# A nearest-neighbour kernel: two gram products of the first batch computed as three one-pass products of split parts

## The diff under test

For the first batch, rows 0 and 1 of the wide parts are no longer fp32 products. ScalarE makes a shrunk high part of each tile as it loads, VectorE the negative rest and a mixed part; TensorE forms high times high and rest times rest in one PSUM part, mixed times mixed in another. ScalarE and GpSimd scale the first and subtract the norms, VectorE joins both into the keys. Row 2 and the second batch stay fp32. The key transposes of the first batch each stand one tile later. The second batch's spread stands behind the first of its four wide tiles and no longer behind the second, ScalarE copies it ahead of the `near` matrices, its seeds of the second batch come later, and one projection moves ahead of two key transposes.

```diff
+        xyz_hi = [p_hi[t // CT][:, t % CT, :] for t in range(DT)]
+        xyz_neg_lo = [p_neg_lo[t // CT][:, t % CT, :] for t in range(DT)]
+        xyz_mid = [p_mid[t // CT][:, t % CT, :] for t in range(DT)]
...
@@ GpSimd @@
+            for r in range(2):
+                columns = slice((r + 1) * P, N)
+                pool.wait_ge(norm_row_copied[0], 1)
+                pool.wait_ge(gram_up_ready, r + 1)
+                nc.gpsimd.tensor_tensor(gram_less[:, r, columns], gram_up[:, r, columns], norm_row[:, 0, columns],
+                                        ALU.subtract).then_inc(gram_less_ready, 1)
             first_p(0)
...
@@ ScalarE @@
+            for t in range(DT):
+                act.wait_ge(xyz_loaded[0][t], 16)
+                nc.scalar.mul(xyz_hi[t], xyz_sb[0][:, t, :], SHRINK / ROOT_UP).then_inc(xyz_hi_ready, 1)
             copy_norm_row(0)
+            for r in range(2):
+
+                columns = slice((r + 1) * P, N)
+                act.wait_ge(neg_half_norm_ready, 1)
+                act.wait_ge(right_main_done, r + 1)
+                nc.scalar.activation(gram_up[:, r, columns], right_ps[0][r], ACT.Identity, scale=UP * (1.0 + EPS),
+                                     bias=neg_half_norm[:, r:r + 1]).then_inc(gram_up_ready, 1)
             first_parts(0, 0)
...
             high(0)
+            high(1)
+            copy_norm_row(1)
             act.wait_ge(consts_ready, 3)
             make_near(0, 0)
-            high(1)
             make_near(0, 1)
-            copy_norm_row(1)
...
-            seed(1, 0)
-            seed(1, 1)
             copy_keyT(1, 2)
...
             make_near(1, 1)
+            seed(1, 0)
+            seed(1, 1)
             make_near(1, 2)
...
@@ VectorE @@
+            def split_xyz(t):
+                dve.wait_ge(xyz_hi_ready, t + 1)
+                nc.vector.scalar_tensor_tensor(
+                    out=xyz_neg_lo[t], in0=xyz_hi[t].bitcast(F32), scalar=ROOT_UP, in1=xyz_sb[0][:, t, :],
+                    op0=ALU.mult, op1=ALU.subtract).then_inc(xyz_neg_lo_ready, 1)
+
+            def mid_xyz(t):
+                dve.wait_ge(xyz_neg_lo_ready, t + 1)
+                nc.vector.scalar_tensor_tensor(
+                    out=xyz_mid[t], in0=xyz_hi[t].bitcast(F32), scalar=1.0 / ROOT_UP, in1=xyz_neg_lo[t].bitcast(F32),
+                    op0=ALU.mult, op1=ALU.add).then_inc(xyz_mid_ready, 1)
+
+            def wide_keys(r):
+                columns = slice((r + 1) * P, N)
+                dve.wait_ge(right_done[0], RIGHT_ORDER.index(r) + 1)
+                dve.wait_ge(gram_less_ready, r + 1)
+                nc.vector.scalar_tensor_tensor(
+                    out=keys[0][:, r, columns], in0=right_mid_ps[r], scalar=-UP, in1=gram_less[:, r, columns],
+                    op0=ALU.mult, op1=ALU.add).then_inc(keys_made[0], 1)
...
             nc.vector.memset(zeros[:, :], 0.0).then_inc(zeros_ready, 1)
+            for t in range(DT):
+                split_xyz(t)
+            mid_xyz(0)
             half_norms(0)
+            dve.wait_ge(half_norm_ready[0], NT)
+            nc.vector.tensor_scalar(out=neg_half_norm[:, :], in0=half_norm[:, 0, 0:2], scalar1=-1.0, scalar2=None,
+                                    op0=ALU.mult).then_inc(neg_half_norm_ready, 1)
+            for t in range(1, DT):
+                mid_xyz(t)
             diag_keys(0)
-            right_keys(0, 0)
+            wide_keys(0)
             nearest(0, 0)
-            right_keys(0, 1)
+            wide_keys(1)
             right_keys(0, 2)
...
@@ TensorE @@
+            def wide(out_ps, r, part, start=False):
+                return nc.tensor.matmul(out_ps, part[:, rows(r)], part[:, (r + 1) * P:N], start=start, stop=True,
+                                        skip_group_check=True)
...
-            for t in range(DT):
-                if t == 1:
+            for r in range(2):
+                for t in range(DT):
+                    pe.wait_ge(xyz_hi_ready, t + 1)
+                    wide(right_ps[0][r], r, xyz_hi[t], start=(r == 0 and t == 0))
+                if r == 0:
                     pe.wait_ge(consts_ready, 3)
                     spread_norms(0)
-                right(0, 0, t)
-            for t in range(DT):
-                right(0, 1, t)
-
-            pe.wait_ge(norm_row_copied[0], 1)
-            transpose_keys(0, 0)
+                for t in range(DT):
+                    pe.wait_ge(xyz_neg_lo_ready, t + 1)
+                    mm = wide(right_ps[0][r], r, xyz_neg_lo[t])
+                mm.then_inc(right_main_done, 1)
+            for r in range(2):
+                for t in range(DT):
+                    pe.wait_ge(xyz_mid_ready, t + 1)
+                    mm = wide(right_mid_ps[r], r, xyz_mid[t])
+                mm.then_inc(right_done[0], 1)
 
             for t in range(DT):
                 diag(1, t)
-                if t in (1, 2):
-                    transpose_keys(0, t)
+                if t >= 1:
+
+                    transpose_keys(0, t - 1)
...
             for t in range(DT):
-                if t == 2:
+                if t == 1:
                     spread_norms(1)
                 right(1, 0, t)
...
             first_project(0, 0, 0)
+            first_project(0, 0, 1)
 
             pe.wait_ge(keyT_copied[1], 1)
             transpose_keys(1, 1)
             transpose_keys(1, 2)
-            first_project(0, 0, 1)
```

More of the change, by code:

```diff
@@ L19 @@
 EPS = 2.0 ** -12
+ROOT_UP = 2.0 ** 6
 SHRINK = 1.0 - 2.0 ** -13
@@ L53, in graph_blocks_kernel @@
         on_diagonal = sb("on_diagonal", [P, B, NT, P], F32)
+        neg_half_norm = sb("neg_half_norm", [P, 2], F32)
         half_norm = sb("half_norm", [P, B, NT], F32)
@@ L77, in graph_blocks_kernel @@
         x_under = [sb(f"x_under{b}", [P, CT, N], F32) for b in range(B)]
+        xyz_hi = [p_hi[t // CT][:, t % CT, :] for t in range(DT)]
+        xyz_neg_lo = [p_neg_lo[t // CT][:, t % CT, :] for t in range(DT)]
+        xyz_mid = [p_mid[t // CT][:, t % CT, :] for t in range(DT)]
+        gram_up = sb("gram_up", [P, 2, N], F32)
+        gram_less = sb("gram_less", [P, 2, N], F32)
         main_up = [xyz_sb[b][:, 0:DT // 2, :].rearrange("q t (j c) -> q (t j) c", c=C) for b in range(B)]
@@ L95, in graph_blocks_kernel @@
         diag_ps = [bank[5], bank[2]]
-        right_ps = [[bank[6][:, 0:3 * P], bank[0][:, 0:2 * P], bank[1][:, 2 * P:3 * P]],
+        right_ps = [[bank[6][:, 0:3 * P], bank[0][:, 0:2 * P], bank[0][:, 3 * P:4 * P]],
                     [bank[3][:, 0:3 * P], bank[1][:, 0:2 * P], bank[0][:, 2 * P:3 * P]]]
+        right_mid_ps = [bank[7][:, 0:3 * P], bank[1][:, 2 * P:4 * P]]
         norm_row_ps = [bank[4], bank[7]]
@@ L113, in graph_blocks_kernel @@
         diag_done = sems("diag_done", B)
+        xyz_hi_ready = sem("xyz_hi_ready")
+        xyz_neg_lo_ready = sem("xyz_neg_lo_ready")
+        xyz_mid_ready = sem("xyz_mid_ready")
+        right_main_done = sem("right_main_done")
+        gram_up_ready = sem("gram_up_ready")
+        gram_less_ready = sem("gram_less_ready")
         half_norm_ready = sems("half_norm_ready", B)
+        neg_half_norm_ready = sem("neg_half_norm_ready")
         norm_row_done = sems("norm_row_done", B)
@@ L329, in _ @@
             high(0)
+            high(1)
+            copy_norm_row(1)
             act.wait_ge(consts_ready, 3)
             make_near(0, 0)
-            high(1)
             make_near(0, 1)
-            copy_norm_row(1)
             make_near(0, 2)
             ninth(1)
+            make_near(0, 3)
+            copy_keyT(1, 1)
             act.wait_ge(w_hi_ready, W_COUNT)
@@ L339, in _ @@
                 nc.scalar.mul(w_hi_eps[:, s, :, :], w_hi[:, s, :, :].bitcast(F32), EPS).then_inc(w_hi_eps_ready, 1)
-            make_near(0, 3)
-            copy_keyT(1, 1)
-            seed(1, 0)
-            seed(1, 1)
             copy_keyT(1, 2)
@@ L501, in right @@
                 mm = nc.tensor.matmul(right_ps[b][r], xyz_sb[b][:, t, rows(r)], xyz_sb[b][:, t, (r + 1) * P:N],
-                                      start=(b == 0 and r == 0 and t == 0), stop=(t == DT - 1), skip_group_check=True)
+                                      start=False, stop=(t == DT - 1),
+                                      skip_group_check=True)
                 if t == DT - 1:
                     mm.then_inc(right_done[b], 1)
+            def wide(out_ps, r, part, start=False):
+                return nc.tensor.matmul(out_ps, part[:, rows(r)], part[:, (r + 1) * P:N], start=start, stop=True,
+                                        skip_group_check=True)
             def spread_norms(b):
```

## The program it belongs to

```python
def _knn_indices(xyz, k):
    sq = jnp.sum(xyz * xyz, axis=1)
    d2 = sq[:, :, None] + sq[:, None, :] - 2.0 * jnp.einsum('bdn,bdm->bnm', xyz, xyz)
    _, idx = jax.lax.top_k(-d2, k)
    return idx
...
for i in range(NUM_BLOCKS):
    shortcut = points
    p = _lrelu(points)
    g = _group_point(p, idx_t)
    c = jnp.einsum('oi,bin->bon', w_center[i], p)
    gn = jnp.einsum('oi,bikn->bokn', w_neighbor[i], g)
    points = (c + gn.sum(axis=2)) / (K + 1.0) + shortcut
```

## Where the time went without the edit

| | |
|---|---|
| median of three runs | 134.75 us (134.39 to 135.04) |
| the profiled execution | 135.29 us |
| its span in the profile | 133.5 us |
| TensorE matmul busy | 129.3 us (97%) |
| VectorE busy | 92.4 us (69%) |
| ScalarE busy | 86.0 us (64%) |
| GpSimd busy | 50.6 us (38%) |
| granted TensorE clock | 1.00 |

### Profiler output for the unedited kernel

How to read it: one execution, slowest core, us unless ns; L and a number is a source line. 1 busy time by engine, 2 the same in 40 slices (tenths; PEclk the granted TensorE clock), 3 DMA queues, 4 the chain that set the end, 5 groups by cost and what they waited for, 6 DMA issues and landing times.

```text
span 133.5 us, 2173 instructions
## 1 busy us (share of the span) xinstructions
PE 129.3 (97%) x769; PEld 113.5 (85%) x769; DVE 92.4 (69%) x172; ACT 86.0 (64%) x156; POOL 50.6 (38%) x51
## 2 busy tenths in 40 slices
PE   6999999999999999999999999999999999999992
PEld 1997997788889988988898899889988998899881
DVE  0025987995557985798579767877787788769701
ACT  3008599997556866676767676766776677667640
POOL 2003653694075207611670257035603650374000
DMA  4996133133000000000000000000000000000044
GB/s 124 354 382 240 37 57 68 25 75 60 0 0 5 0 2 0 0 0 0 0 0 0 0 0 0 5 0 0 0 0 0 0 0 0 0 5 0 0 157 157
DMA packets 7318, 5.85 MB, mean 44 GB/s; under 512 B 4624, under 2 KB 5392, under 8 KB 7312
## 3 DMA queue, kind: packets, MB, share of 16 engines
q1 hardware_dynamic: 7312, 5.77, 14.1%
HBM read 3.67 MB, written 1.05 MB: 35 GB/s over the span
## 4 chain that ended last, share of the span: by engine, by line
PE 79%; DVE 0%; issue 0%; DVEq 0%
PE bank L604 37%; PE bank L532 20%; PE bank L539 10%; PE bank L592 5%; PE bank L524 5%; PE bank L615 1%; PE bank L518 0%; DVE x_sb L485 0%; DVEq L484 0%
## 5 line engine op out<-in xcount | busy, mean ns | idle before, releaser
L198 POOL TENSOR_TENSOR p_mid<-p_hi,p_neg_lo 128x512 fp32r<-128x512 f32 x28 | 36.2, 1295 | 52.5 <-DVE p_neg_lo L420 52.5
L604 PE MATMUL bank<-near,proj_hi 128*128 128x512 f32 x108 | 33.4, 390 | 0.0
L604 PE MATMUL bank<-near,proj_lo 128*128 128x512 f32 x108 | 33.3, 389 | 0.0
L420 DVE SCALAR_TENSOR_TENSOR p_neg_lo<-p_hi,p_up 128x512 fp32r<-128x512 f32 x28 | 19.4, 692 | 16.0 <-ACT p_hi L288 15.4
L288 ACT ACTIVATE p_hi<-p_up 128x512 fp32r<-128x512 f32 x28 | 17.7, 632 | 16.8 <-DVE p_up L413 16.8
L604 PEld LDWEIGHTS bank<-near,proj_lo 128*128 128x128 f32 x108 | 20.3, 188 | 4.3
L604 PEld LDWEIGHTS bank<-near,proj_hi 128*128 128x128 f32 x108 | 19.8, 188 | 3.7
L297 ACT CAST proj_hi<-xyz_sb 128x512 fp32r<-128x512 f32 x28 | 17.2, 620 | 8.7 <-DVE xyz_sb L428 8.7
L532 PE MATMUL bank<-w_neg_lo,p_neg_lo 128*128 128x256 f32 x112 | 21.4, 283 | 0.0
L532 PE MATMUL bank<-w_hi,p_hi 128*128 128x256 f32 x112 | 21.4, 283 | 0.0
L413 DVE SCALAR_TENSOR_TENSOR p_up<-bank,p_slope 128x512 f32<-128x512 f32 x28 | 19.2, 685 | 3.0 <-ACT p_slope L284 3.0
(11 more groups left out here) (51 smaller groups left out, 116.9 us busy)
## 6 DMA issues: line engine op xcount, KB each, us to landing
xyz_sb<-in_ctx_dram SPq DMA_DIRECT2D x8, 256.0 KB, 5.5
x_sb<-in_x_dram SPq DMA_DIRECT2D x2, 512.0 KB, 5.6
out_dram<-x_sb SPq DMA_DIRECT2D x3, 256.0 KB, 2.0
w_sb<-in_fside_BxSxS_dram SPq DMA_DIRECT2D x2, 256.0 KB, 6.3
out_dram<-x_sb SPq DMA_DIRECT2D x2, 128.0 KB, 1.7
markedT<-marked SPq DMA_TRANSPOSE x8, 2.4
```

Of the source, the lines that this page charges most:

```text
L198: nc.gpsimd.tensor_tensor(p_mid[b][:, t, :], p_hi[b][:, t, :].bitcast(F32), p_neg_lo[b][:, t, :].bitcast(F32), ALU.add).then_inc(p_mid_rea ...
L420: nc.vector.scalar_tensor_tensor(out=p_neg_lo[b][:, t, :], in0=p_hi[b][:, t, :].bitcast(F32), scalar=UP, in1=p_up[b][:, t, :], op0=ALU.mul ...
L604: mm = nc.tensor.matmul(points[b][o][:, :], part[:, m, rows(o)], near[b][:, m, :], start=False, stop=(h == 1 and part is proj_lo[b] and i ...
```

## Timing with the edit

Run time stayed within half a per cent, down by 0.4%.

| | median | against the kernel before, 95% interval |
|---|---|---|
| kernel before | 135.22 us (20 runs) | |
| changed kernel | 134.63 us (20 runs) | 0.996 [0.9941, 0.9979] |
| changed kernel, second set beside the experiments | 135.08 us (12 runs; before 135.16) | 0.9984 [0.9958, 1.0009] |

The first set says 0.2 to 0.6% faster. The second lies in the same direction and its interval takes in no change at all; the two intervals overlap from 0.9958 to 0.9979.

What follows compares the result with a forecast made beforehand. TensorE, busy for 97% of the span, was taken as the bound. Of 0.7 us freed most is given back; the hidden 0.29 us and a little of the rest make 0.4 us: 134.35 us, range 133.6 to 135.2.

Steps and rivals of the forecast that it cites:

- What the products save: First batch's wide products on TensorE: 4.3 us of fp32 matmuls replaced by 3.6 us of one-pass matmuls, freeing 0.7 us.
- The moved projection: A projection put ahead of the second transposes can hide the 0.29 us for which TensorE waits at 25.61.
- That most of the 0.7 us is given back, and a little of it remains,: TensorE reaches the second spread by about 19.0, waits until about 20.0; the hidden 0.29 us and a little remain.
- the second batch's half norms: On VectorE, nearly full until then: their start moves from 18.59 us before to near 19.1.
- the spread of the first batch's half norms: First spread on TensorE: half norms 0.6 us later, with about 0.4 us of waiting on TensorE.
- VectorE's first search for the eight largest keys: First top-8 search on VectorE, put about 0.5 us later, with the splits added to VectorE's work.

## Afterwards

### Why the prediction was right in its time and wrong in its parts

**The main cause.** The split products save TensorE 0.6 us and give it back in waits; the part of the change that is shown to bring time by itself is the one projection moved ahead of two of the second batch's key transposes, which fills a wait of TensorE for keys. Moved alone in the kernel before, it gave a ratio of 0.9956 [0.9926, 0.9985], as much as the whole change in its first set (0.996) and more than in its second (0.9984). All of the change without it gave 0.9988 [0.996, 1.0016]. How much this line brings inside the changed kernel is less sure. Timed side by side, the changed kernel took 135.08 us and the same kernel with that projection put back 135.04. From the start of the right parts of the gram to the end of the span, traces show 124.82 and 124.81 us for the changed kernel, 124.99 with the projection put back, 125.05 before and 124.46 with the projection alone.

**What the products save** was about right: forecast 0.7 us of TensorE, measured 0.63 and 0.61 in the two traces of the changed kernel (3.68 and 3.70 us for 4.31).

**The moved projection** was right in its mechanism and too small in size, and this is the term that was mis-sized. I took the 0.29 us for which the row of the transposes shows TensorE idle. From start to start the gap is 0.46 us, since the modelled end of the matmul ahead hides the rest; the traces show 0.53 us less up to the first mix with that line alone.

**That most of the 0.7 us is given back, and a little of it remains,** had the right place and the wrong remainder. In both traces of the changed kernel TensorE waits 0.71 us for the second batch's half norms ahead of the product that spreads them (forecast about 1.0). Ahead of the spread of the first batch's half norms it waits 0.33 us in one (forecast 0.4) and not at all in the other; there the spared wait came back in part, as 0.27 us in the first step behind the first mix. What is left of the products' saving is too small to be measured. The forecast's own times left nothing of it either: a spread that starts at 20.0 us, 0.44 for it and 0.65 for the tile that now stands behind it end at 21.09, and before TensorE was past both at 20.94. The sum came near by luck: by itself the projection brings more than forecast, the products bring less, and the two errors offset each other.

**VectorE's first search for the eight largest keys** was the wrong step. I put it 0.5 us later, for the splits on VectorE. In one trace it came 5.88 us after the start of the right parts of the gram, and 5.52 in the second trace of the changed kernel (14.41 - 8.89), instead of 4.83 before: 1.05 and 0.69 us later. The last link in both is one that the prediction left out, the detour of the products' result through ScalarE and GpSimd, 0.59 and 1.02 us, for which VectorE stood 0.39 and 0.61 us. So the detour accounts for that much, and 0.66 and 0.08 us are left for the splits and the rest; no run shortened the detour to test it. The 384-column subtraction takes GpSimd 1.02 us, while VectorE makes the 384-column keys with two input tiles in 0.56. The Trainium skill's "GPSIMD Engine Reference", section 4.1, "Engine selection", says that GpSimd is about half as fast at two-input elementwise work; the trace agrees, with a factor of 1.8 here and of 1.9 for 512 columns (1296 ns for `p_mid`, 693 for `p_neg_lo`).

**Why TensorE waits for the second batch's half norms.** VectorE started them 0.57 us later than before in one trace and 0.23 in the other, counted from the start of the right parts (10.71 and 10.37 us against 10.14), where 0.5 had been forecast. The larger share of the wait is TensorE's own: it came to their spread 1.08 and 1.41 us sooner than before, 0.65 of it because the spread stands one tile earlier. With the spread, its copy, the seeds and the projection in their old order TensorE waited 0.06 us there, but 0.53 and 1.2 us ahead of the second batch's key transposes, and the kernel took 1.0042 [1.0019, 1.0066] of the time before.

**The key transposes a tile later** were left out of my sum. With the new order alone and the products left in fp32, VectorE waited 1.38 us for copied keys, and the kernel took 1.0046 [1.002, 1.0071] of the time before. The trace puts VectorE's wait down to these transposes; how much of the loss is theirs and how much the earlier spread's is not shown.

**Why sparing TensorE's wait for the second batch's half norms would not have helped.** With VectorE making those half norms ahead of a search, TensorE no longer waited there, and the kernel took 0.9972 [0.9946, 0.9998] of the time before, between the two ratios of the changed kernel. About 0.3 us came out ahead of the second batch's later key transposes, 0.25 in the first mix and just ahead of it, and 0.43 in the first step.

**What stays open.** Whether the whole change is worse than the one projection alone: 124.82 and 124.81 us against 124.46 from the start of the right parts to the end of the span point that way, the timed intervals overlap. The one projection on top of the new half-norm order without the products wasn't tried.

### What to carry to other kernels

An engine that is busy for 97% of the span still has gaps, and work that stands right behind a wait and doesn't need it can be worth more than a cheaper product: here it took 0.58 us off the median by itself, while the products with the rest of the order took off nothing that the runs can tell. Look for such a filler first. Measure a gap from the start of one instruction to the start of the next, less the pace of the instructions between, and not by the idle time in its row. When faster products lengthen the way of their results to the next engine, write down that way, engine by engine, before counting the saving.

### What the runs showed of the hardware

The first matmuls run at half pace until a moment that differs from one execution to the next: 0.213 and then 0.111 us for the same record, with the change between 4 and 5 us in one execution of the changed kernel and near 7 us in another, where the granted clock reads 1.00. A window of that other execution (columns as above):

```profile
6.00:7.00 1.00, 1.00 (x6) 1.00 (x6) 0.34 (x1) 0.63 (x1) 0.00 (x0) 1.00 1.02 375
```

In the microsecond behind it there are 11 such records. With the loads' landing this moves the start of the right parts by 1.3 us over eight traces, more than the whole change. So a single pair of spans doesn't measure a change of this size.
